# A macaron block whose expert layers sort the tokens of three sequences by expert and use plain four-byte products

## What was changed

The kernel is rewritten around the expert layers.

- One sequence of four per expert layer (the first in FFN1, the last in FFN2) stays dense: 16 units, each of 256 tokens by one expert. The other 1536 tokens are sorted: VectorE ranks them, TensorE counts positions, and GpSimd scatters each normalised token to two rows of a DRAM tensor by 24 indirect DMAs. 19 blocks of 256 rows are then processed: the first 256 rows of each expert, and 11 blocks that a plan computed on the chip assigns (empty ones are processed too). For these 11 the weights are loaded from DRAM at an address in a register. Results go back to the same rows, and 24 indirect DMAs gather them.
- Before the first scatter the whole DRAM tensor (15,360 rows of 512 bytes) is filled with zeros.
- All products of the expert layers are plain float32: no high and low parts, one gelu. A unit is 4 products of 256 columns (up) and 8 of 128 columns (down), the latter with the hidden values as the stationary operand, so that tokens are on the output partitions and the gate's probability is a per-partition scalar.
- In attention, q and k keep the three F32R products. The bias of k is added by one more F32R product (2 rows) into PSUM in place of a VectorE addition. The 16 products per sequence of the denominator go to four different groups of 32 output partitions. The order of the steps is new.

```diff
-WU = 10
-LAG = 2
+ROWS = 256
+REGION = 1536
+FIXED = E
+OVER = 11
+BLOCKS = FIXED + OVER
+SORTED_ROWS = E * REGION + (OVER + 1) * ROWS
+DENSE = {FFN1: 0, FFN2: NB - 1}
+UNITS = {FFN1: DENSE_UNITS + BLOCK_UNITS, FFN2: BLOCK_UNITS + DENSE_UNITS}
...
+    between = {
+        0: [("probs", FFN1, 0), ("norm", FFN1, 1, 0, 4)],
+        1: [("tr", FFN1, 1, 0, 4, "C"), ("stats", FFN1, 2, 0, 4)],
+        2: [("lg", FFN1, 1, "C"), ("rank", FFN1, 1)],
+        3: [("pos", FFN1, 1, "C"), ("probs", FFN1, 1), ("norm", FFN1, 2, 0, 4), ("sc", FFN1, 1)],
+        4: [("tr", FFN1, 2, 0, 4, "C"), ("stats", FFN1, 3, 0, 4)],
+        5: [("lg", FFN1, 2, "C"), ("rank", FFN1, 2)],
+        6: [("pos", FFN1, 2, "C"), ("probs", FFN1, 2), ("norm", FFN1, 3, 0, 4), ("sc", FFN1, 2)],
...
# SyncE
+            sp.wait_ge(zeros_ready, 1)
+            per = SORTED_ROWS // P
+            fill_v = xs.rearrange("(p i) d -> p (i d)", i=per)
+            for a, b in ((0, 24), (24, 48), (48, 72), (72, 96), (96, per)):
+                sp.dma_start(fill_v[:, a * P:b * P], zeros[:, 0:(b - a) * P]).then_inc(filled, 16)
...
+                elif kind == "ld":
+                    wait_scatters(sp, 3 * (half_of(r) + 1))
...
+                        o = over_no(r, i)
+                        sp.wait_ge(plan_ready, half_of(r) + 1)
+                        if o >= WR_SLOTS:
+                            sp.wait_ge(b_free, before + 1)
+                        first = sp.value_load(plan[0:1, 0, i - FIXED:i - FIXED + 1], min_val=0, max_val=SORTED_ROWS - ROWS)
+                        rows_i = xs[bass.ds(first, ROWS), :]
+                    sp.dma_start(xsb[:, b % XS_SLOTS, :, :], rows_i.rearrange("(t p) d -> p t d", p=P))\
+                        .then_inc(xs_loaded[b % XS_SLOTS], 16)
+                    if i >= FIXED:
+                        e = sp.value_load(plan[0:1, 1, i - FIXED:i - FIXED + 1], min_val=0, max_val=E - 1)
+                        sp.dma_start(wr[:, s, 0, :], w1[bass.ds(e, 1), :, :].rearrange("e k f -> k (e f)")).then_inc(wr_loaded[s], 16)
+                        sp.dma_start(wr[:, s, 1, :].rearrange("k (c d) -> k c d", c=HC),
+                                     w2_v[bass.ds(e, 1), :, :, :].rearrange("e k c d -> k (e c) d")).then_inc(wr_loaded[s], 16)
+                        sp.dma_start(b2r[:, s, :], b2[bass.ds(e, 1), :].rearrange("e d -> (e d)").partition_broadcast(P))\
+                            .then_inc(wr_loaded[s], 16)
...
# TensorE, up
-                    for j in range(2):
-                        cs = slice(j * BANK, (j + 1) * BANK)
-                        last = split3(ps(st)[:, cs], wh, wl, xh[:, b, cs], xl[:, b, cs], True, True)
+                    for c in range(HC):
+                        last = nc.tensor.matmul(ps(st)[:, c * ROWS:(c + 1) * ROWS], w[:, c * P:(c + 1) * P], src, start=True, stop=True)
# TensorE, down
-                        last = split3(psB[:, j, :], wh, wl, hh[:, slot(k), cs], hl[:, slot(k), cs], c == 0, c == HC - 1)
+                    for t in range(2):
+                        for c in range(HC):
+                            last = nc.tensor.matmul(bank(g)[:, t * P:(t + 1) * P], hid[:, g % 2, c * ROWS + t * P:c * ROWS + (t + 1) * P],
+                                                    w[:, c, :], start=(c == 0), stop=(c == HC - 1))
# TensorE, K and den
+                        last = nc.tensor.matmul(ps(st)[:, cs], ones2[:, :], bkr[:, cs], start=False, stop=True)
...
-                    for c in range(HP):
-                        last = nc.tensor.matmul(den_ps(hf), ksum[:, 16 * c:16 * (c + 1)],
-                                                qm[:, c, hf * BANK // 2:(hf + 1) * BANK // 2],
+                    for c in range(0, HP, 2):
+                        for lh in range(2):
+                            for cp in range(2):
+                                g = 32 * (2 * lh + cp)
+                                last = nc.tensor.matmul(den_ps[g:g + 32, :], ksum[:, 32 * (c + cp):32 * (c + cp + 1)],
+                                                        qm[:, c + cp, lh * 2 * P:(lh + 1) * 2 * P], start=(c == 0), stop=(c == HP - 2))
# ScalarE, up
-                        nc.scalar.activation(hh[:, slot(k), :], ps(st), ACT.Gelu, bias=bias)
-                        nc.scalar.activation(hid[:, k % 2, :], ps(st), ACT.Gelu, bias=bias).then_inc(hid_ready, 1)
+                    for c in range(HC):
+                        last = nc.scalar.activation(hid[:, g % 2, cs], ps(st)[:, cs], ACT.Gelu, bias=bias)
+                    last.then_inc(hid_ready, 1)
# VectorE, down
-                        last = nc.vector.scalar_tensor_tensor(dst, psB[:, j, :], cols[:, 32 + e:33 + e], pb[:, g % 2, cs],
-                                                              ALU.add, ALU.mult)
+                        nc.vector.tensor_tensor(ysb[:, b % YS_SLOTS, :, :], two_tiles, bias.unsqueeze(1).to_broadcast([P, 2, P]), ALU.add)\
+                            .then_inc(b_free, 1)
...
# VectorE, probs
+                    dve.wait_ge(exp_ready, q + 1)
...
# GpSimd (exp_ready comes from its rank step)
+                elif kind == "sc":
+                    c = routed_no[r, n]
+                    if c == 0:
+                        pool.wait_ge(filled, 80)
+                    pool.wait_ge(slots_ready, c + 1)
+                    for k in range(2):
+                        for t in range(ST):
+                            nc.gpsimd.indirect_dma_start(
+                                out=xs[:, :], out_offset=bass.IndirectOffsetOnAxis(ap=slots[:, c, k, t:t + 1], axis=0),
+                                in_=tokr[:, tok_slot(r, n), t, :], in_offset=None).then_inc(scattered[c % 2], 16)
```

More of the change, by code:

```diff
@@ new lines @@
+REGION = 1536
[4 more added lines that the diff above has]
+DENSE = {FFN1: 0, FFN2: NB - 1}
+DENSE_UNITS = [("dense", h, e) for h in range(2) for e in range(E)]
+BLOCK_UNITS = [("block", 0, i) for i in range(BLOCKS)]
+UNITS = {FFN1: DENSE_UNITS + BLOCK_UNITS, FFN2: BLOCK_UNITS + DENSE_UNITS}
+PER_FFN = len(DENSE_UNITS) + BLOCKS
+FIRST_BLOCK = {FFN1: len(DENSE_UNITS), FFN2: 0}
+XS_SLOTS = 3
+WR_SLOTS = 3
+YS_SLOTS = 3
+FIRST = """Q.n.0 Kf.n.1 K.n.2 Qf.n.0 Kf.n.2 kv.n.0 x0 Q.n.1 kv.n.1 K.n.3 Qf.n.1 x1 Q.n.2 kv.n.2 Kf.n.3 Qf.n.2 Q.n.3 x2"""
@@ L122, in timeline @@
[L122 to L131, removed]
@@ L177, in timeline @@
[L177 to L188, removed]
+                t.extend(EXTRA.get((n, int(kind[1:])), ()))
+            elif batch[a[0]] >= 0 and not (kind == "oT" and batch[a[0]] == 2):
+                t.append((kind, batch[a[0]], *(int(v) for v in a[1:])))
@@ new lines, in ffn @@
+    def ffn(r, between, tail=()):
+        first = FIRST_BLOCK[r]
+        blocks = range(first, first + BLOCKS)
+        for i in range(2):
+            if r == FFN2:
+                t.append(("ld", r, i))
+        if r == FFN2:
+            t.append(("tin", r, 0, "C"))
+        for k in range(PER_FFN):
+            if k + 2 in blocks:
+                t.append(("ld", r, k + 2 - first))
+            if k + 1 in blocks:
+                t.append(("tin", r, k + 1 - first, "C"))
+            t.append(("up", r, k))
+            t.extend(between.get(k, ()))
+            if k:
+                t.append(("down", r, k - 1))
+                if k - 1 in blocks:
+                    t.append(("st", r, k - 1 - first))
+        t.extend(tail)
+        t.append(("down", r, PER_FFN - 1))
+        if PER_FFN - 1 in blocks:
+            t.append(("st", r, BLOCKS - 1))
@@ new lines, in timeline @@
+    for h in range(2):
+        t.append(("stats", FFN1, 0, 2 * h, 2 * h + 2))
+    for h in range(2):
+        t.append(("norm", FFN1, 0, 2 * h, 2 * h + 2))
+        t.append(("tr", FFN1, 0, 2 * h, 2 * h + 2, "C"))
+    t += [("bias", "A"), ("stats", FFN1, 1, 0, 4), ("lg", FFN1, 0, "C"), ("rank", FFN1, 0), ("marks",)]
+    between = {
[6 more added lines that the diff above has]
+        6: [("pos", FFN1, 2, "C"), ("probs", FFN1, 2), ("norm", FFN1, 3, 0, 4), ("sc", FFN1, 2)],
+        7: [("tr", FFN1, 3, 0, 4, "C")],
+        8: [("lg", FFN1, 3, "C"), ("rank", FFN1, 3)],
+        9: [("pos", FFN1, 3, "C"), ("probs", FFN1, 3), ("sc", FFN1, 3)],
+        10: [("plan", FFN1, "C"), ("gain",)],
+        11: [("ostats", FFN1, 0, 0, 2), ("xsh", FFN1, 0)],
+        12: [("fin", FFN1, 0, 0, 2)],
+        14: [("xsh", FFN1, 1), ("xsh", FFN1, 2), ("xsh", FFN1, 3)],
+        15: [("wsplit", 0)],
+        16: [("consts",)],
+        17: [("ostats", FFN1, 0, 2, 4), ("bkrow",), ("wsplit", 1)],
+        18: [("fin", FFN1, 0, 2, 4), ("prep", 0), ("prep", 1), ("prep", 2)],
+        21: [("bvwo", "A")],
+        22: [("wvT", "A")],
+        24: [("VW", 0, "A"), ("VW", 1, "A")],
+        26: [("stats", ATT, 0, 0, 4)],
+        28: [("norm", ATT, 0, 0, 4)],
+        30: [("xT", 0, "C")],
+    }
@@ new lines, in timeline @@
+    ffn(FFN1, between, [("K", 0, 0)])
+    t += [("gat", FFN1, 1), ("K", 0, 1), ("Kf", 0, 0)]
+    steps_of(FIRST, 0)
+    steps_of(BATCH0, 0)
```

(121 more changed lines are left out.)

1380 lines of the change are left out of this document (683 added, 697 removed).

## The computation

```python
x = x + 0.5 * moe(layernorm(x))          # FFN1
x = x + attention(layernorm(x))          # linear attention, 16 heads of 64
x = x + 0.5 * moe(layernorm(x))          # FFN2, the same weights

def moe(x):                              # 8 experts, 128 -> 512 -> 128
    logits = (x @ gate_w + gate_b) / 0.9
    gate_probs = softmax(logits, kept only where it is one of the top 2)
    h = gelu(einsum('bsd,edf->bsef', x, w1) + b1)
    expert_out = einsum('bsef,efd->bsed', h, w2) + b2
    out = einsum('bse,bsed->bsd', gate_probs, expert_out)
    return layernorm(out) * ln_g + ln_b

def attention(x):                        # q, k, v with biases
    qm, km = elu(q) + 1, elu(k) + 1
    kv = einsum('nshd,nshm->nhmd', km, v)
    z = 1 / (einsum('nlhd,nhd->nlh', qm, sum(km, axis=1)) + 1e-6)
    return einsum('nlhd,nhmd,nlh->nlhm', qm, kv, z) @ wo + bo
```

## The kernel as it stood

| what | us |
|---|---|
| median of 3 runs (lowest to highest) | 600.08 (597.93 to 601.36) |
| profiled execution, span | 599.8 |
| PE busy | 559.8 (93%) |
| DVE busy | 427.7 (71%) |
| ACT busy | 358.7 (60%) |
| POOL busy | 300.0 (50%) |
| chain that ended last: PE, DVE, POOL | 72%, 15%, 7% |
| DMA moved | 26.43 MB, mean 44 GB/s |

### Its profile

One profiled execution on the slowest core, in us unless ns is written; L12 is line 12 of the kernel. 1 busy time (PEld: TensorE's weight loads), 2 busy tenths in 40 slices (PEclk: granted clock), 3 DMA queues, 4 the chain that ended last, 5 costly groups with the idle time before them and its releaser, 6 DMA issues.

```text
span 599.8 us, 6796 instructions
## 1 busy us (share of the span) xinstructions
PE 559.8 (93%) x2421; PEld 407.1 (68%) x2421; DVE 427.7 (71%) x608; ACT 358.7 (60%) x388; POOL 300.0 (50%) x209
## 2 busy tenths in 40 slices
PE   6699898899999998999899999999899999999992
PEld 5478676678887885654554555557778888877871
DVE  6876899776468669597686795675668655757657
ACT  2657676578677765534314433526767777777770
POOL 4549977894956225469222342200953332595231
PEclk8889999899999999999899998999999999999997
DMA  5151240130311100000000000002110211103111
GB/s 151 36 180 67 72 152 24 59 119 1 106 35 66 42 0 1 1 0 1 0 2 1 2 0 1 0 2 98 46 36 0 95 49 37 45 27 105 36 36 36
DMA packets 17253, 26.43 MB, mean 44 GB/s; under 512 B 1418, under 2 KB 11203, under 8 KB 17219
## 3 DMA queue, kind: packets, MB, share of 16 engines
q1 hardware_dynamic: 16448, 25.44, 13.3%
q10 hardware_dynamic: 770, 0.55, 0.4%
HBM read 24.81 MB, written 1.18 MB: 43 GB/s over the span
## 4 chain that ended last, share of the span: by engine, by line
PE 72%; DVE 15%; POOL 7%; issue 3%; ACT 1%; DMA 1%; DVEq 0%; SPq 0%; POOLq 0%; ACTq 0%
PE psA L568 10%; PE psA L569 9%; PE psA L570 9%; PE psB L568 8%; PE psB L570 8%; PE psB L569 8%; PE psC L757 5%; PE psC L776 4%; PE psB L728 4%; DVE hl L1037 4%; POOL tok L495 3%; DVE km L1143 2%; POOL rstd L1204 1%; DVE bst L925 1%; PE psC L737 1%
## 5 line engine op out<-in xcount | busy, mean ns | idle before, releaser
L1037 DVE TENSOR_TENSOR hl<-hid,hh 128x1024 fp32r<-128x1024 f32 x128 | 190.5, 1492 | 92.1 <-ACT hid L844 89.6
L843 ACT ACTIVATE hh<-psA,cols 128x1024 fp32r<-128x1024 f32 x127 | 141.9, 1117 | 123.9 <-PE psA L570 114.7
L844 ACT ACTIVATE hid<-psA,cols 128x1024 f32<-128x1024 f32 x127 | 140.6, 1107 | 0.0
L1317 POOL TENSOR_TENSOR acc<-acc,gated 128x1024 f32<-128x1024 f32 x27 | 85.5, 3167 | 108.3 <-DVE gated L1060 108.3
L568 PE MATMUL psB<-hh,Wh 128*128 128x512 f32 x256 | 105.0, 410 | 6.3 <-DVE hl L1037 5.1
L568 PE MATMUL psA<-xh,Wh 128*128 128x512 f32 x256 | 103.4, 404 | 2.0 <-POOL Wl L1279 1.6
L569 PE MATMUL psA<-xl,Wh 128*128 128x512 f32 x256 | 102.5, 400 | 0.0
L570 PE MATMUL psB<-hh,Wl 128*128 128x512 f32 x256 | 101.9, 398 | 0.0
L569 PE MATMUL psB<-hl,Wh 128*128 128x512 f32 x256 | 101.3, 396 | 0.0
L570 PE MATMUL psA<-xh,Wl 128*128 128x512 f32 x256 | 101.2, 395 | 0.0
L568 PEld LDWEIGHTS psB<-hh,Wh 128*128 128x128 f32 x256 | 48.6, 190 | 20.7 <-DVE hl L1037 8.8
(11 more groups left out here) (172 smaller groups left out, 775.5 us busy)
## 6 DMA issues: line engine op xcount, KB each, us to landing
pb<-gate_table SPq DMA_DIRECT2D x32, 512.0 KB, 3.9
stage<-in_L_ffn_w_dram SPq DMA_DIRECT2D x14, 256.0 KB, 3.3
stage<-in_L_ffn_w_dram ACTq DMA_DIRECT2D x2, 256.0 KB, 3.9
x<-in_L_attn_x_dram SPq DMA_DIRECT2D x2, 256.0 KB, 4.6
x<-in_L_attn_x_dram SPq DMA_DIRECT2D x1, 512.0 KB, 6.9
stage<-in_L_attn_wq_dram SPq DMA_DIRECT2D x2, 256.0 KB, 3.3
wo_sb<-in_L_attn_wo_dram SPq DMA_DIRECT2D x1, 512.0 KB, 4.9
stage<-in_L_attn_wk_dram SPq DMA_DIRECT2D x2, 256.0 KB, 3.3
```

The costliest lines, as they stand in the source:

```text
L843: nc.scalar.activation(hh[:, slot(k), :], ps(st), ACT.Gelu, bias=bias)
L844: nc.scalar.activation(hid[:, k % 2, :], ps(st), ACT.Gelu, bias=bias).then_inc(hid_ready, 1)
L1037: nc.vector.tensor_tensor(hl[:, slot(k), cs], hid[:, k % 2, cs], hh[:, slot(k), cs].bitcast(F32), ALU.subtract).then_inc(hl_ready, 1)
L1317: nc.gpsimd.tensor_tensor(acc[:, b, :], acc[:, b, :], gated[:, g % 2, :], ALU.add).then_inc(acc_added, 1)
```

## Expected

The prediction took TensorE to bound both expert layers. Its terms summed to 600 - 91 + 37 = 546, less some 20 us, giving 526 us, 8 times in 10 between 490 and 570.

## Timing with the edit

The kernel now needs 20.7% more time.

| | before | after |
|---|---|---|
| median, us (lowest to highest) | 599.0 (597.89 to 601.36) | 723.06 (722.42 to 723.98) |
| ratio to before, 95% interval | 1 | 1.207 (1.202 to 1.212) |
| profiled execution, span, us | 599.8 | 721.0 |
| PE / DVE / ACT / POOL busy, us | 560 / 428 / 359 / 300 | 558 / 255 / 211 / 210 |
| mean granted clock of TensorE | 0.972 | 0.814 |

The forecast was 526 us. VectorE and ScalarE have 40% less to do, as the change means them to; TensorE is busy as long as before, in a span 121 us longer. In the experiments an execution that took over 1.5% longer than the fastest of its kernel is left out of the figures (one of four in one kernel, two of four in another).

What follows compares the result with a forecast made beforehand.

Steps and rivals of the forecast that it cites:

- changes little: Attention: denominator's 28.3 us shrinks by about 18, key bias adds 7 us, routing and transposes about 10.
- Their lateness: The 11 planned blocks per layer, over 640 KB each with three slots: perhaps 0.7 us late each, 15 us in two layers.
- The rival that the prediction named: Planned blocks and hand-overs: register-addressed loads and indirect DMAs take several microseconds each on issuing engines, 609 us; chance of slower 0.07.
- Units were put at 3.6 us: Expert layers: 4 x 0.45 + 8 x 0.227 = 3.6 us a unit, about 3.9 with a block's two transposes.
- The 91 us of gain from shorter products: Both expert layers: TensorE's products fall from 355 us to 264 us, 91 us less.
- The zero filling: Before the first scatter: moves 7.9 MB; GpSimd waits, VectorE lacks its exponentials and units are held back, 12 us.
- VectorE's routing steps: First ten units: VectorE's many small routing steps may cost another 5 us.
- The 20 us credited for losses of the old layers at their starts and ends: Old dense layers: some 20 us lost in second gelu, weight splits and broadcast waits, subtracted from the forecast.

## Review

### Why the prediction was wrong

**The main cause.** 526 us were forecast. The kernel took 723.1 us against 599.0, 124 more, and 112 of them are attention, 294 us against 182, though TensorE's own work there hardly changed. The sorted tokens of the first expert layer have to be gathered, combined and normalised, and those of the second ranked and scattered, and these chains are queued among attention's steps on in-order engines. With them taken out of attention, and attention's own layer norms of three sequences with them, attention took 200 us, its granted clock 0.89 in place of 0.77. So 94 us of that stage's 294 come from having these steps inside it: 48 of idle time, about 14 of TensorE's own work, the rest half clock (an estimate from busy time times granted clock). The kernel as a whole got no faster by it (771.9 us), since the moved steps then stood in the open for 133 us. One part is priced by itself: with plain DMAs issued by SyncE in place of GpSimd's indirect ones, which leaves out the placing by expert, attention took 258 us, 36 less, and the kernel 680.5. The rest is not priced one by one; the traces show TensorE waiting behind the normalised tokens and running at half clock afterwards. The 18 us between 200 and the 182 of the kernel before are open but for 7 that an early release of the K products from PSUM gave back. The kernel before put products of its second expert layer among attention's last ones (from 381.1 us on), which the new one doesn't; what that is worth was not measured.

**Attention "changes little".** This is the step of the prediction that failed. It summed the products that were added and removed (18 us less of denominator, 7 more of key bias, 10 more of routing) and took TensorE's busy time for the stage's time. In those terms it was right: work at full clock is 168 us before and 169 after, and the denominator fell from 28.3 to 12.9 us. What it left out is that attention before had 9 us of idle time in 182 and a clock of 0.97, and that a chain of GpSimd, VectorE and TensorE, each in order, was being put into it six times.

**The planned blocks, a term that was far too small.** Their lateness was put at 15 us for both layers. At 3.9 us each the 22 would have taken 86, and they took 93 + 87 = 180 (without 4 us of folding products among the first eleven): 94 more. The prediction saw three slots and 640 KB per block, but asked only whether the weights arrive in time. What was late was the small load of rows, queued behind the wait for the weights' slot. Ahead of it, the kernel took 661.7 us, 61 less. The rival that the prediction named, loads at register addresses that take several microseconds each on their issuing engine, gave 609 us with 53 us more in these blocks. Its place was right and its mechanism was not: the rows land in 2.1 us and the weights in 2.8, and one DMA holds SyncE for 0.35 to 0.40 us. With the rows ahead of that wait a block of the first layer still took 5.5 us on average (60 us for eleven, without the folding products): the rows of the next block stood behind the weights' wait of the one ahead, with 4.2 us of issuing and 2.4 of landing behind it.

**The clock was left out.** Nothing in the prediction had TensorE run below full clock. In the planned blocks 3.5 us of waiting left it at half clock for most of the next block: 10.4 us a block, and 7.5 with products that nobody reads put into the wait, which added 224 of them and took 38 us off the kernel. The mean granted clock fell from 0.972 to 0.814. The kernel before already hinted at this: TensorE was idle for 4.6 us between 90 and 120 us, at a granted clock of 0.94, and not at all between 150 and 180, at 1.00.

**The products were priced rightly.** Units were put at 3.6 us, and 3.9 with transposes. In the first layer three fixed blocks in a row start 3.7 us apart (93.6 to 101.0); those of the second start 3.8 to 4.6 us apart at a clock of 1.00, with other small products among them. The 91 us of gain from shorter products was there by these prices, and was taken back, above all by the 94 us of the planned blocks.

**Smaller terms.** The zero filling was put at 12 us of stall. GpSimd waited 12.5 us for it; TensorE's longest wait in the dense units, for normalised tokens, was 5.0. The 16 dense units of the first layer took about 81 us (10 to 93.6, less 2 of a sorted block) against 58 for their products and 17 for both stalls, the filling and VectorE's routing steps (put at 5); the routing's own products and half clock at the start are in them. The 20 us credited for losses of the old layers at their starts and ends had no row behind them, and no run prices them.

**The sum.** 526 us, and 113 for attention (1 less had been forecast, 112 more were measured), and 79 for the planned blocks beyond the 15 in it, make 718. The other terms together were 5 us off the 723, and single ones by more, so that they partly cancelled.

**What stays open.** With the rows loaded ahead of the weights' wait and plain DMAs in attention together, the kernel took 621.8 us (ratio 1.039, 1.030 to 1.048), still slower than before, though it leaves out the placing of tokens by expert in attention. Releasing the K products from PSUM early gave about 4 us more, within the noise, and an interleaving of attention's own steps close to the old one was 8 us slower. An order of SyncE's program in which no load of rows stands behind a wait for weights was not tried. Whether an order of steps exists in which the expert layers' chains hide in attention wasn't found.

### What to carry to other kernels

Work off the busiest engine is not free where queues are in order: for each chain that is put among another stage's steps, follow it through every engine to the one that sets the pace, and compare its latency with the idle time that stage has. In an issuing engine's program, put a small early load ahead of every wait that only a later load needs, and count what stands behind such a wait: here 4.2 us of issuing and 2.4 of landing, against 3.9 us of a block's products. A wait of TensorE that comes back in each block can cost it again in half clock, so price a block by what follows the wait as well.

### What the runs showed of the hardware

- An indirect DMA of 128 rows held GpSimd 0.96 us and the next started 1.26 us after it started; scatters landed 2.2 us after issue, gathers 2.5 (medians).
- A DMA issued by SyncE mostly took 0.35 to 0.40 us of its time, and fetching an address from SBUF into a register 0.26 plus 0.15 us.
- 3.2 us of useless products per block in front of a wait made the kernel 38 us faster, at a granted clock of 1.00 in the planned blocks of the first layer in place of 0.72.
- Products of 256 columns that write to four different groups of 32 output partitions overlapped: 128 records of 0.57 us each took 12.9 us in all, where 128 with 16 output partitions had taken 28.3 in the kernel before.
